# Attention kernel on Trainium2: rope and normalisation moved on GpSimd, output products by halves of queries and kinds from tile 3, GpSimd waiting for VectorE in the last pair

## The chip, the cores and the metric

The kernel runs on the 8 cores of one Trainium2 chip, each core with one image of the batch and no traffic between cores. A core has TensorE (PE in the profile; PEld is its weight load), VectorE (DVE), ScalarE (ACT), GpSimd (POOL), and a queue that issues DMAs (SP). The metric is device time in microseconds of the slowest core.

## What is computed

```python
x = x + conv(gn(x))            # gn: group norm, 32 groups; x is (8, 32, 32, 768), N = 1024 tokens
qkv = xn @ qkv_w + qkv_b       # 12 heads of 64
q, k = q * cos + rot_half(q) * sin, k * cos + rot_half(k) * sin
attn = softmax((q * SCALE) @ k.T)
out = (attn @ v) @ proj_w + proj_b
```

Everything is float32. The kernel reaches that precision on TensorE by splitting each operand into a rounded high part and a low part (operand minus high part), and by adding three products: high x high, high x low, low x high.

## The kernel before

Heads are worked in PAIRS = 6 pairs. A pair has four units (head 0 or 1, first or second half of 512 queries), a unit eight tiles of 128 keys, so a pair has 32 tiles. "Tile i" below means pass i of the loop over the tiles that every engine runs through in the same program, each at its own pace; pair p's loop is 32 passes. In pass i:

- TensorE makes the scores of tile i+2 (two matmuls, L1058 and L1059), jobs on the two banks `by` (maxima of scores for a later unit at L1101, the row of negated maxima at L1107, the sums of exponentials at L1111 and L1112), a share of the next pair's q, k, v projections (L996, by `X_PLAN`) and the value products of tile i (L1071, L1077).
- ScalarE makes two exponentials of tile i+2: `p_hi` (L611) and the exact one in `st` (L612); it evacuates projections (L625), casts q and k (L636), v (L643), weights (L591), and copies sums.
- VectorE makes `p_lo` (L804), the maxima (L825), the low part of v (L818), of weights (L793), of q and k (L814), adds the two products of rope (L810), closes a unit (L837, L839) and takes reciprocals (L846, L851).
- GpSimd adds up the exponentials (`acc`, L523 and L528, folded to `acc_sum` at L536), makes `sum_lo` (L541), multiplies for rope (L508, L509) and normalises attended values (`att`, L552) by reciprocals that a DMA has spread over the rows.
- SP's queue issues all DMAs in program order and waits in order too: rope's turned halves (`rot`, L350), copies of q and k to their operand buffers (L364), column sums (L376), reciprocals (L382, L387), weights (L338, L465), residuals (`res`, L428, L444), and the output (L473).

The order is written out by hand in tables of tile numbers (`ROPE`, `ROPE_ADD`, `ROUND`, `LOW`, `NORMALISE`, `SPLIT_W`). Waits are counts on semaphores; `st` has three banks, `by` two, `bx` one.

The last pair has no next projection. In its tiles TensorE does the output projection over the first four pairs instead (`OUT_PLAN`, L1014, a job being 128 output channels x 512 queries and 12 matmuls, two tiles a job, all in the one bank `bx`), which VectorE adds to the residual (L864). For this the output weights `wp` are split (ScalarE L760, GpSimd L571) by `WP_SPLIT`, and attended values into high (ScalarE L681) and low parts (VectorE L856) by `ATT_SPLIT`; the low and high parts lie in buffers that are free by then, so that the profile names them `w_hi`, `w_lo`, `xn_hi`, `q_hi`, `k_hi`, `ka`, `kb` and so on. The products over the last two pairs are the tail after the loop (`TAIL`, eight banks, evacuated at L984).

Of the kernel before, what the change touches and what calls it, by code (L numbers as in the profile page):

```python
# [12 lines left out]
N, C, H = 1024, 768, 12  # L13
D = C // H
# [63 lines left out]
NORMALISE = {22: -1, 31: 1}  # L78
# [8 lines left out]
OUT_JOBS = [(n // HALVES, n % HALVES, 0, OUT_PAIRS) for n in range(CT * HALVES)]  # L87

OUT_FIRST, OUT_PRODUCTS = 6, 3 * OUT_PAIRS
OUT_PLAN = {i: [] for i in range(TILES)}  # L90
for _n, _job in enumerate(OUT_JOBS):
    OUT_PLAN[OUT_FIRST + 2 * _n].append((_job, 0, OUT_PRODUCTS // 2))
    OUT_PLAN[OUT_FIRST + 2 * _n + 1].append((_job, OUT_PRODUCTS // 2, OUT_PRODUCTS))
# [81 lines left out]
def build(nc, xT, wqkv, bqkv, ropeT, wp, bp, out):  # L175
# [12 lines left out]
    with ExitStack() as ctx:  # L188
# [54 lines left out]
        res = [sin2[:], cos2[:], raw["v"][:], raw["q"][:], raw["k"][:], rot[:]]  # L243
# [5 lines left out]
        def att_part(t, half, low):  # L249

            if t in late_pieces:
                return late_pieces[t][low][:, half * Q:half * Q + Q]
            return pieces[low * HALVES * (LAST - 1) + HALVES * t + half]
# [80 lines left out]
        def _(sp):  # L334
# [43 lines left out]
            def spread_reciprocals(unit):  # L378
# [5 lines left out]
                if n >= 2:  # L384

                    sp.wait_ge(att_done, n - 1)
# [23 lines left out]
            for p in range(PAIRS):  # L410
# [6 lines left out]
                if nxt:  # L417
                    if p:
                        load_w("k", e)
                    load_w("v", e)  # L420
                else:
                    for t in range(len(wp_raw), CT):
# [4 lines left out]
                    for c in range(2):  # L427
# [3 lines left out]
                if nxt:  # L431
                    for half in range(HALVES):
                        rotate(e, "q", half)
                else:
                    for c in range(2, CT):
                        if c == 2:
                            sp.wait_ge(x_done, X_AT["tr", LAST, 1] + 1)
                        elif c == 3:
                            for h in range(2):
                                sp.wait_ge(set_load[h]["q"], PAIRS * SET["q"])  # L440
                                sp.wait_ge(kb_load[h], PAIRS * 16)
                        elif c == 5:
                            sp.wait_ge(wplo_done, CT)
# [804 lines left out]
```

## Time and profile before

| | us |
|---|---|
| median of 3 runs | 531.07 (530.38 to 531.15) |
| the profiled execution | 531.23 |
| its span on the slowest core (core 3) | 529.5 |
| spans of the 8 cores | 525.3 to 529.5 |
| busy: TensorE / VectorE / ScalarE / GpSimd | 477.8 / 420.1 / 348.7 / 360.4 |

The span runs from the first to the last instruction. Busy time of TensorE is modelled from overlapping matmuls, so the distance between two starts says more than the length of one. A number in brackets at the end of a timeline row is the time that the engine sat idle before it, and what ended that.

### The profile page before, as it was taken

The numbers are of one execution on the slowest core, as the hardware profiler recorded it, in microseconds if no ns is written. First come the engines' busy times: TensorE is split into PE (matmuls) and PEld (weight loads), VectorE is DVE, ScalarE is ACT, GpSimd is POOL, SyncE is SP. The second block draws the span as 40 slices with busy tenths as digits, with TensorE's granted clock in tenths as the row PEclk, the third lists the DMA queues.
The fourth block names the chain that finished last, engine by engine and source line by source line (L and its number), as shares of the span: only waits on it lengthen the run. The fifth ranks groups of instructions, "written<-read, shape, count | busy, mean of one in ns | idle before, by whom it ended". The sixth has DMA issues, their size and how long they took to land.

```text
span 529.5 us, 7023 instructions; the slowest of 8 cores (525.3 to 529.5 us)
## 1 busy us (share of the span) xinstructions
PE 477.8 (90%) x2086; PEld 371.6 (70%) x2086; DVE 420.1 (79%) x625; ACT 348.7 (66%) x606; POOL 360.4 (68%) x271
## 2 busy tenths in 40 slices
PE   0399999989999999999899999999999728999997
PEld 0288578666887777887778877788777416877785
DVE  5666579988788988779888898878898798575665
ACT  0442368878778687877788697777877928454630
POOL 5100039997769998698998599986989964535620
PEclk9999999999999999999999999999999958999999
DMA  8626721330622335214324235062145632200006
GB/s 208 199 59 141 177 71 30 81 81 21 151 70 71 87 74 121 79 40 121 71 61 110 71 89 121 21 150 70 42 107 172 132 127 107 72 4 1 20 12 238
DMA packets 24229, 48.72 MB, mean 92 GB/s; under 512 B 9344, under 2 KB 9344, under 8 KB 24192
## 3 DMA queue, kind: packets, MB, share of 16 engines
q1 hardware_dynamic: 24192, 48.28, 35.3%
q8 instruction: 17, 0.28, 0.2%
q14 instruction: 20, 0.16, 0.1%
HBM read 19.80 MB, written 3.19 MB: 43 GB/s over the span
## 4 chain that ended last, share of the span: by engine, by line
PE 66%; DVE 12%; issue 9%; ACT 8%; DMA 3%; POOL 1%; SPq 1%; ACTq 0%; DVEq 0%; POOLq 0%
PE bx L996 16%; PE by L1101 7%; PE bx L1014 7%; PE u L1077 6%; PE st L1058 6%; PE st L1059 6%; PE u L1071 6%; PE st L996 4%; DVE maxes L825 3%; DMA att<-xT 2%; ACT st L612 2%; DVE p_lo L804 2%; DVE raw_k L810 2%; PE by L1107 2%; PE st L1014 2%
## 5 line engine op out<-in xcount | busy, mean ns | idle before, releaser
L611 ACT ACTIVATE p_hi<-st 128x512 fp32r<-128x512 f32 x192 | 114.9, 598 | 86.7 <-PE st L1059 84.5
L804 DVE TENSOR_TENSOR p_lo<-st,p_hi 128x512 fp32r<-128x512 f32 x192 | 130.7, 683 | 22.6 <-ACT st L612 21.8
L528 POOL TENSOR_TENSOR acc<-acc,p_hi 128x512 f32<-128x512 f32 x92 | 126.5, 1396 | 27.8 <-ACT p_hi L611 23.1
L825 DVE TENSOR_REDUCE maxes<-by 128x1 f32<-128x512 f32 x192 | 124.7, 683 | 25.3 <-PE by L1101 25.2
L612 ACT ACTIVATE st<-st 128x512 f32<-128x512 f32 x192 | 114.5, 596 | 0.0
L523 POOL TENSOR_TENSOR acc<-p_hi 128x512 f32<-128x512 f32 x46 | 62.9, 1386 | 49.3 <-ACT p_hi L611 49.3
L1077 PE MATMUL u<-p_lo,vs 128*128 128x512 f32 x192 | 77.9, 406 | 5.2 <-DVE p_lo L804 3.7
L1071 PE MATMUL u<-p_hi,vs 128*128 128x512 f32 x192 | 77.7, 405 | 1.5 <-issue 1.5
L1058 PE MATMUL st<-qa,ka 128*128 128x512 f32 x192 | 76.2, 397 | 2.6 <-ACT qb L649 2.6
L1101 PE MATMUL by<-ka,qa 128*128 128x512 f32 x184 | 65.2, 408 | 13.6 <-DVE maxes L825 13.1
L1059 PE MATMUL st<-qb,kb 128*128 128x512 f32 x192 | 75.7, 394 | 0.0
L996 PE MATMUL bx<-xn_hi,w_hi 128*128 128x512 f32 x174 | 68.5, 394 | 0.2 <-DVE w_lo L793 0.2
L996 PE MATMUL bx<-xn_lo,w_hi 128*128 128x512 f32 x174 | 68.3, 392 | 0.0
L996 PE MATMUL bx<-xn_hi,w_lo 128*128 128x512 f32 x174 | 68.2, 392 | 0.0
L1101 PEld LDWEIGHTS by<-ka,qa 128*128 128x128 f32 x184 | 35.0, 190 | 28.5 <-DVE maxes L825 20.8
L1077 PEld LDWEIGHTS u<-p_lo,vs 128*128 128x128 f32 x192 | 36.7, 191 | 18.4 <-DVE p_lo L804 7.6
L541 POOL TENSOR_TENSOR sum_lo<-acc_sum,sum_hi 128x512 fp32r<-128x512 f32 x23 | 31.1, 1351 | 22.1 <-ACT sum_hi L677 21.8
L1058 PEld LDWEIGHTS st<-qa,ka 128*128 128x128 f32 x192 | 36.4, 190 | 11.8 <-issue 4.7
L1071 PEld LDWEIGHTS u<-p_hi,vs 128*128 128x128 f32 x192 | 36.6, 191 | 9.6 <-issue 3.2
L1059 PEld LDWEIGHTS st<-qb,kb 128*128 128x128 f32 x192 | 36.4, 189 | 8.0
L996 PEld LDWEIGHTS bx<-xn_hi,w_hi 128*128 128x128 f32 x174 | 32.7, 188 | 8.6 <-ACT raw_k L625 0.7
L996 PEld LDWEIGHTS bx<-xn_hi,w_lo 128*128 128x128 f32 x174 | 32.7, 188 | 7.1
(211 smaller groups left out, 802.8 us busy)
## 6 DMA issues: line engine op xcount, KB each, us to landing
w_raw<-wqkv SPq DMA_DIRECT2D x16, 384.0 KB, 3.7
ka<-k_hi SPq DMA_DIRECT2D x24, 256.0 KB, 4.3
att<-xT SPq DMA_DIRECT2D x6, 512.0 KB, 9.4
rot<-raw_q SPq DMA_DIRECT2D x48, 64.0 KB, 2.0
qa<-q_hi SPq DMA_DIRECT2D x12, 256.0 KB, 3.0
qb<-q_hi SPq DMA_DIRECT2D x12, 256.0 KB, 3.7
qa<-raw_q SPq DMA_DIRECT2D x12, 256.0 KB, 4.3
kb<-raw_k SPq DMA_DIRECT2D x12, 256.0 KB, 4.4
```

The source lines that it names most:

```text
L523: m = g.tensor_tensor(acc[:, j], p_hi[:, j], p_hi[:, 2 + j], ALU.add)
L528: m = g.tensor_tensor(acc[:, j], acc[:, j], p_hi[:, 2 * r + j], ALU.add)
L611: a.activation(p_hi[:, k], st[:, n % ST], ACT.Exp, scale=SCALE).then_inc(hi_done, 1)
L612: a.activation(st[:, n % ST], st[:, n % ST], ACT.Exp, scale=SCALE).then_inc(exp_done, 1)
L804: v.tensor_tensor(p_lo[:, n % (KT // 2)], st[:, n % ST], p_hi[:, i % KT], ALU.subtract).then_inc(lo_done, 1)
L825: v.tensor_reduce(maxes[:, i // 2, i % 2:i % 2 + 1], by[:, bank], AX.X, ALU.max, negate=True).then_inc(y_free[bank], 1)
L996: return t_.matmul(bank, wt[:, t * P:t * P + P], xt[:, t * N + half * Q:t * N + half * Q + Q], start=i == 0, stop=i == PROD - 1)
L1058: t_.matmul(st[:, n % ST], ka[h][:, key], qa[h][:, qs], start=True, stop=False)
L1059: t_.matmul(st[:, n % ST], kb[h][:, key], qb[h][:, qs], start=False, stop=True).then_inc(st_done, 1)
L1071: t_.matmul(u1[:], vs[h][:, k, 0:2 * D], p_hi[:, k], start=k == 0, stop=k == KT - 1)
L1077: t_.matmul(u2[:], vs[h][:, k, D:3 * D], p_lo[:, n % (KT // 2)], start=k == 0, stop=k == KT - 1).then_inc(pv_done, 1)
L1101: m = t_.matmul(by[:, bank], queries[:, qt * P:qt * P + P], keys[:, kh * Q:kh * Q + Q], start=True, stop=True)
```

## The change

The diff does these things:

1. **Rope.** `ROPE` puts GpSimd's multiplications at tiles 6 and 9 (halves of q), 14 and 18 (halves of k), where they stood at 7, 8 and both at 14. `ROPE_ADD` on VectorE goes to 8, 11, 17, 19. The low part of k (`LOW`) moves from tile 20 to 21. The DMAs of q's first half are issued before the load of the v weights.
2. **Normalisation.** Instead of one head at a time (tiles 22 and 31), a whole pair is normalised at tile 22 of the next pair, 128 rows at once. `att_done` now counts pairs.
3. **Output weights and attended values** are split earlier: weights 0 to 3 on ScalarE in tiles 27 to 30 of the pair before the last, on GpSimd from tile 29 there to tile 2 of the last pair; the first half of the queries' high parts in tile 31 and tile 0, the second half's in tiles 5 and 7; low parts one a tile in tiles 0 to 3 and 8 to 11.
4. **Output jobs** go by halves of queries (all six channels of the first half, then of the second), start at tile 3 and leave out tiles 9, 14, 19, 24, 28; the last ends with tile 31. Within a job the products go by kind: four high x high, four high x low, four low x high, each waiting only for what it reads.
5. **`GIVE_WAY`**: in tiles 1, 2, 3, 5, 9, 10, 11, 13 of the last pair GpSimd waits, ahead of its additions or weight split, until VectorE has made a given number of attended low parts.
6. On VectorE the low part of v now stands behind `p_lo`, and the residuals take other buffers and another order.

```diff
-ROPE = {7: [("q", 0)], 8: [("q", 1)], 14: [("k", 0), ("k", 1)]}
-ROPE_ADD = {10: [("q", 0)], 11: [("q", 1)], 19: [("k", 0), ("k", 1)]}
+ROPE = {6: ("q", 0), 9: ("q", 1), 14: ("k", 0), 18: ("k", 1)}
+ROPE_ADD = {8: ("q", 0), 11: ("q", 1), 17: ("k", 0), 19: ("k", 1)}
-LOW = {16: "q", 20: "k"}
+LOW = {16: "q", 21: "k"}
-NORMALISE = {22: -1, 31: 1}
+NORMALISE = 22
+OUT_TILES = [i for i in range(3, TILES) if i not in (9, 14, 19, 24, 28)]
+WP_HIGH = {(LAST - 1, 27): 0, (LAST - 1, 28): 1, (LAST - 1, 29): 2, (LAST - 1, 30): 3, (LAST, 8): 4, (LAST, 10): 5}
+WP_LOW = {(LAST - 1, 29): 0, (LAST - 1, 31): 1, (LAST, 0): 2, (LAST, 2): 3, (LAST, 8): 4, (LAST, 10): 5}
+GIVE_WAY = {1: 1, 2: 2, 3: 3, 5: 4, 9: 5, 10: 6, 11: 7, 13: 8}
...
                     if i % KT == 1 and p * UNITS + i // KT:
                         split_sum(p * UNITS + i // KT - 1)
+                    if p == LAST and i in GIVE_WAY:
+
+                        pool.wait_ge(attlo_done, GIVE_WAY[i])
                     if i % 2 and i + 1 < TILES and p * UNITS + (i + 1) // KT < LAST_UNIT:
                         add_up(p, i + 1)
...
                 for i in range(first, last):
-                    if i % 3 == 0:
-
-                        pe.wait_ge(wplo_done, job[2] + i // 3 + 1)
-                        pe.wait_ge(attlo_done, 2 * (job[2] + i // 3) + job[1] + 1)
+                    kind, t = divmod(i, OUT_PAIRS)
+                    if kind == 0:
+
+                        pe.wait_ge(wphi_done, t + 1)
+                        pe.wait_ge(atthi_done, ATT_AT[t, job[1]] + 1)
+                    elif kind == 1:
+                        pe.wait_ge(attlo_done, ATT_AT[t, job[1]] + 1)
+                    else:
+                        pe.wait_ge(wplo_done, t + 1)
                     m = out_product(i, bx[:], job)
```

GpSimd from the fold at the end of the pair before the last, before; the `xn_lo` rows are weight splits.

```order
L536 TENSOR_TENSOR acc_sum<-acc 128x512 [waits y_done0,acc_done]
L571 TENSOR_TENSOR xn_lo<-w_raw,xn_hi 128x768 [waits wphi_done]
L571 TENSOR_TENSOR xn_lo<-rot,xn_hi 128x768 [waits wphi_done]
L541 TENSOR_TENSOR sum_lo<-acc_sum,sum_hi 128x512 [waits sumhi_done]
L523 TENSOR_TENSOR acc<-p_hi 128x512 [waits fold_done,hi_done]
```

The same place after the change.

```order
L545 TENSOR_TENSOR acc_sum<-acc 128x512 [waits y_done0,acc_done]
L582 TENSOR_TENSOR xn_lo<-w_raw,xn_hi 128x768 [waits wphi_done]
L582 TENSOR_TENSOR xn_lo<-rot,xn_hi 128x768 [waits wphi_done]
L582 TENSOR_TENSOR xn_lo<-sin2,xn_hi 128x768 [waits wphi_done]
L550 TENSOR_TENSOR sum_lo<-acc_sum,sum_hi 128x512 [waits sumhi_done]
L532 TENSOR_TENSOR acc<-p_hi 128x512 [waits fold_done,hi_done,attlo_done]
L532 TENSOR_TENSOR acc<-p_hi 128x512
L582 TENSOR_TENSOR xn_lo<-cos2,xn_hi 128x768 [waits wphi_done,attlo_done]
L537 TENSOR_TENSOR acc<-acc,p_hi 128x512 [waits acc_done,hi_done,attlo_done]
```

The third weight split has come ahead of `sum_lo`, the normalisation that stood before the fold's successors is gone, and each group that follows waits for VectorE's low parts (`attlo_done`).

GpSimd in a middle pair, from k's rope to the fold, before.

```order
L536 TENSOR_TENSOR acc_sum<-acc 128x512
L508 TENSOR_TENSOR raw_k<-raw_k,cos2 128x512
L509 TENSOR_TENSOR rot<-rot,sin2 128x512
L508 TENSOR_TENSOR raw_k<-raw_k,cos2 128x512
L509 TENSOR_TENSOR rot<-rot,sin2 128x512
L541 TENSOR_TENSOR sum_lo<-acc_sum,sum_hi 128x512
L523 TENSOR_TENSOR acc<-p_hi 128x512 x2
L528 TENSOR_TENSOR acc<-acc,p_hi 128x512 x4
```

And after.

```order
L545 TENSOR_TENSOR acc_sum<-acc 128x512
L517 TENSOR_TENSOR raw_k<-raw_k,cos2 128x512
L518 TENSOR_TENSOR rot<-rot,sin2 128x512
L550 TENSOR_TENSOR sum_lo<-acc_sum,sum_hi 128x512
L532 TENSOR_TENSOR acc<-p_hi 128x512 x2
L517 TENSOR_TENSOR raw_k<-raw_k,cos2 128x512
L518 TENSOR_TENSOR rot<-rot,sin2 128x512
L537 TENSOR_TENSOR acc<-acc,p_hi 128x512 x4
```

The second half's two multiplications have moved behind `sum_lo` and the first two additions.

TensorE in tile 4 of the last pair after the change, where the program before has no output product yet.

```order
L1073 MATMUL st<-qa0,ka0 128x512 [waits lo_done]
L1074 MATMUL st<-qb0,kb0 128x512
L1122 MATMUL by<-ident_r,neg_m 128x128 [waits negm_done,y_free0]
L1086 MATMUL u1<-p_hi,vs0 128x512 [waits hi_done]
L1092 MATMUL u2<-p_lo,vs0 128x512 [waits lo_done]
L1024 MATMUL bx<-w_hi,xn_hi 128x512 [waits attlo_done] x2
L1024 MATMUL bx<-xn_hi,xn_lo 128x512 [waits wplo_done] x3
L1024 MATMUL bx<-xn_lo 128x512 [waits wplo_done]
```

The six products at its end are the second half of the first job: the last two high x low, which wait for the third and fourth low parts, and the four low x high.

## Rows read from the trace of the kernel before

**Rows 1.** Page: busy time by engine; TensorE's granted clock in 40 slices.

```profile
PE 477.8 (90%) x2086; PEld 371.6 (70%) x2086; DVE 420.1 (79%) x625; ACT 348.7 (66%) x606; POOL 360.4 (68%) x271
...
PEclk9999999999999999999999999999999958999999
```

**Rows 2.** Busy time by stretch: length, PE, PEld, DVE, ACT, POOL, clock, DMA, GB/s.

```profile
130.00:201.00 71.00, 69.53 (x311) 54.25 (x312) 60.15 (x91) 55.37 (x98) 60.36 (x44) 1.00 0.35 84
...
412.00:434.00 22.00, 9.04 (x38) 5.61 (x38) 20.10 (x17) 14.20 (x26) 19.84 (x15) 0.79 0.58 156
434.00:447.50 13.50, 11.73 (x43) 8.93 (x43) 12.21 (x20) 10.28 (x19) 4.46 (x3) 0.84 0.07 25
447.50:510.00 62.50, 61.67 (x261) 49.08 (x262) 38.97 (x65) 32.62 (x60) 31.18 (x23) 0.97 0.12 40
```

**Rows 3.** VectorE in order of time: start, length, operation.

```profile
422.05 10.56 DVE L856 TENSOR_TENSOR w_hi<-att,xn_hi 128x512 fp32r<-128x512 f32 x1
432.54 0.68 DVE L856 TENSOR_TENSOR w_lo<-att,xn_hi 128x512 fp32r<-128x512 f32 x1
```

**Rows 4.** GpSimd in order of time, the same stretch.

```profile
416.31 2.51 POOL L552 TENSOR_TENSOR att<-att,recip_b 64x512 f32<-64x512 f32 x2
...
422.38 1.27 POOL L541 TENSOR_TENSOR sum_lo<-acc_sum,sum_hi 128x512 fp32r<-128x512 f32 x1
...
429.58 2.48 POOL L528 TENSOR_TENSOR acc<-acc,p_hi 128x512 f32<-128x512 f32 x2
440.56 2.62 POOL L528 TENSOR_TENSOR acc<-acc,p_hi 128x512 f32<-128x512 f32 x2 [8.50 <-ACT p_hi L611]
```

**Rows 5.** TensorE in order of time, 433 to 448.

```profile
433.87 1.39 PE L1101 MATMUL by<-ka,qa 128*128 128x512 f32 x2 [10.88 <-DVE maxes L825]
...
438.38 0.40 PE L1058 MATMUL st<-qa,ka 128*128 128x512 f32 x1
...
440.91 0.40 PE L1014 MATMUL bx<-xn_hi 128*128 128x512 f32 x1
...
447.57 0.50 PE L1014 MATMUL bx<-xn_hi 128*128 128x512 f32 x1 [1.83 <-DVE sin L864]
```

**Rows 6.** ScalarE in order of time, 415 to 422.

```profile
415.01 0.58 ACT L667 COPY t<-u 64x512 f32<-64x512 f32 x1
...
417.71 0.84 ACT L760 CAST xn_hi<-w_raw 128x768 fp32r<-128x768 f32 x1
418.44 0.84 ACT L760 CAST xn_hi<-rot 128x768 fp32r<-128x768 f32 x1
...
420.68 1.15 ACT L681 CAST xn_hi<-att 128x512 fp32r<-128x512 f32 x2
```

**Rows 7.** Pair 4, tiles 17 to 20: ScalarE's sum, then GpSimd.

```profile
386.24 0.60 ACT L677 CAST sum_hi<-acc_sum 128x512 fp32r<-128x512 f32 x1
...
388.44 1.29 POOL L508 TENSOR_TENSOR raw_k<-raw_k,cos 128x512 f32<-128x512 f32 x1 [1.32 <-DMA rot<-raw_k]
...
390.94 1.74 POOL L541 TENSOR_TENSOR sum_lo<-acc_sum,sum_hi 128x512 fp32r<-128x512 f32 x1
```

**Rows 8.** VectorE where GpSimd is busy: a group over all pairs, pair 4.

```profile
L810 DVE TENSOR_TENSOR raw_k<-raw_k,rot 128x512 f32<-128x512 f32 x10 | 14.8, 1520 | 0.0
...
372.78 1.18 DVE L810 TENSOR_TENSOR raw_q<-raw_q,rot 128x512 f32<-128x512 f32 x1
...
377.81 2.06 DVE L793 SCALAR_TENSOR_TENSOR w_lo<-w_raw,rstd,w_hi 128x768 fp32r<-128x768 f32 x1 [0.88 <-ACT w_hi L591]
...
394.35 2.37 DVE L814 TENSOR_TENSOR raw_k<-raw_k,k_hi 128x1024 fp32r<-128x1024 f32 x1 [0.52 <-ACT k_hi L636]
396.64 2.09 DVE L804 TENSOR_TENSOR p_lo<-st,p_hi 128x512 fp32r<-128x512 f32 x3
```

**Rows 9.** The start of the tail: VectorE.

```profile
508.06 0.75 DVE L864 SCALAR_TENSOR_TENSOR rot<-bx,bias_p,rot 128x512 f32<-128x512 f32 x1 [0.25 <-PE bx L1014]
509.83 0.68 DVE L958 TENSOR_TENSOR t<-u,t 64x512 f32<-64x512 f32 x1 [1.02 <-ACT t L770]
```

More of the change, by code:

```diff
@@ L252, in att_part @@
                 return late_pieces[t][low][:, half * Q:half * Q + Q]
-            return pieces[low * HALVES * (LAST - 1) + HALVES * t + half]
+            return pieces[(half * 2 + low) * (LAST - 1) + t]
         def att_hi(t, half):
@@ L426, in _ @@
                     sp.wait_ge(wplo_done, len(wp_raw))
-                    for c in range(2):
+                    for c in range(1, 3):
                         sp.dma_start(res[c], res_v[c]).then_inc(res_load[c], 16)
@@ L431, in _ @@
                 if nxt:
-                    for half in range(HALVES):
-                        rotate(e, "q", half)
-                else:
[L435 to L443, printed above, removed]
+                    rotate(e, "q", 1)
+                else:
+                    for h in range(2):
+                        sp.wait_ge(set_load[h]["q"], PAIRS * SET["q"])
+                        sp.wait_ge(kb_load[h], PAIRS * 16)
+                    for c in range(3, 5):
                         sp.dma_start(res[c], res_v[c]).then_inc(res_load[c], 16)
@@ L541, in split_sum, with normalise, normalise_pair @@
                 g.tensor_tensor(sum_lo[:], acc_sum[:], sum_hi[:], ALU.subtract).then_inc(sumlo_done, 1)
[L543 to L552 removed]
+            def normalise(pair, rows, cols):
+                for j in range(cols // Q):
+                    cut = slice(j * Q, j * Q + Q)
+                    out_att = att[rows, pair, cut]
+                    m = g.tensor_tensor(out_att, out_att, recip_b[rows, cut], ALU.mult)
                 m.then_inc(att_done, 1)
[L554 to L556 removed]
+            def normalise_pair(pair):
+                pool.wait_ge(rb_load, (2 * pair + 2) * 16)
+                pool.wait_ge(u_free, pair * UNITS + UNITS)
+                normalise(pair, slice(0, P), N)
             pool.wait_ge(gn_dve, 5)
@@ L677, in split_sum, with split_att @@
                 a.copy(sum_hi[:], acc_sum[:]).then_inc(sumhi_done, 1)
-            def split_att(t, halves=range(HALVES)):
-                for half in halves:
-                    a.copy(att_hi(t, half), att[:, t, half * Q:half * Q + Q]).then_inc(atthi_done, 1)
+            def split_att(t, half):
+                a.copy(att_hi(t, half), att[:, t, half * Q:half * Q + Q]).then_inc(atthi_done, 1)
             def round_x(t):
@@ L935, in _ @@
                         p_low(p + (i + 2) // TILES, (i + 2) % TILES)
+                    if i in turned_v:
+                        v_lo(*turned_v[i])
                     if nxt and i in splits and (splits[i], e + (splits[i] == "q")) in W_AT:
                         split_next(splits[i], e + (splits[i] == "q"))
-                    if nxt:
-                        for job in ROPE_ADD.get(i, ()):
-                            rope_add(e, *job)
+                    if nxt and i in ROPE_ADD:
+                        rope_add(e, *ROPE_ADD[i])
                     if nxt and i in LOW:
@@ L945, in _ @@
                     if p == LAST:
-                        for t in ATT_SPLIT.get(i, ()):
-                            if t == 2:
+                        for t, half in ATT_LOW.get((p, i), ()):
+                            if (t, half) == (0, 1):
                                 for h in range(2):
```

111 lines of the change are left out of this document (55 added, 56 removed).

## The prediction

> **What bounds the kernel now.** I read the page first: TensorE is busy 90% of the span, VectorE 79%, and PEclk, a row of nines, falls in slices 32 and 33 alone, about 413 to 437 us [rows 1]. The second view is busy time by stretch [rows 2]. A pair of heads takes about 71 us (130 to 201) and starts 311 matmuls in it, one every 0.23 us: the middle pairs are bound by TensorE, with gaps of a few microseconds each. The last pair is different. From 412 to 434 there are 38 matmuls, 8.7 us of work in 22 us; from 434 to 447.5 there are 43, 9.9 in 13.5; from 447.5 to 510 there are 261, 60.0 in 62.5. So the last pair loses 13.3 + 3.6 + 2.5 = 19.4 us, two thirds of it in its first 22.
>
> Then the timelines of 405 to 460. One VectorE subtraction, the low part of the first attended piece, takes 10.56 us where its sister takes 0.68 [rows 3]. During it GpSimd runs seven operations without a pause, from 422.38 to 432.06, and then waits for ScalarE; the subtraction ends 0.55 us after GpSimd stops [rows 4]. TensorE stands still for 10.88 us, waiting for the row maximum queued behind the subtraction [rows 5]. The granted clock is 0.79 and 0.84 in these two stretches, which means that TensorE ran at its lower level, 1.2 instead of 2.4 GHz, for part of them, after it had stood still; at 447.57 it waits once more, 1.83 us, for a bank that VectorE clears late.
>
> **What a blocked VectorE operation costs.** Elsewhere an operation of VectorE that reads two operands from SBUF and meets a busy GpSimd waits until GpSimd's current operation ends: 2.06 us instead of 1.01 at 377.81, 1.18 instead of 0.68 at 372.78 [rows 8]. The next GpSimd operation is the one that is stretched then, to 1.74 instead of 1.26 (390.94) [rows 7]. The price is 0.2 to 1.3 us; over all pairs the ten adds of k average 1.52 us, so they can't have lost many turns. The case of 422.05 is the only long one. The Trainium skill ("SBUF — State Buffer", Who interferes with whom) says that whichever of the two issues first holds the shared pair for its whole instruction and the other blocks. The ordinary cases agree; the 10.56 us spans seven instructions and does not.
>
> **Part 1, GpSimd gives way.** In the last pair GpSimd now waits, at eight tiles, until VectorE has made a given number of low parts; it can keep VectorE out for at most the operations between two such waits (1.25 + 2.5 us). Queued behind these waits are only its own running sums and two weight splits. I walk through the tiles with durations from [rows 3, 4, 6]: on VectorE a maximum or a p_lo costs 0.60, an attended low part 0.60, closing a unit 1.3; on ScalarE a tile's two exponentials 1.0, a 768-column cast 0.73, a 512-column one 0.55.
> ScalarE first. It reaches the closing copy of the old unit at 415.01. Two weight casts and two attended casts now stand ahead of it (two further weight casts fall mostly into its idle time before 409.7): 2 x 0.73 + 2 x 0.55 = 2.5 us, so the copy moves to 417.5. VectorE closes the unit by 419.4, does two maxima, one p_lo, the v low part and the first attended low part by 422.4. GpSimd at that moment has just finished its third weight split (running sum done 416.3, as before, then 3 x 1.8) and waits for ScalarE's sum. Tile 1 ends on VectorE with a low part that meets the new running sum: 426.0. Tile 2 meets the fourth weight split, 429.6. Tile 3 meets two additions, 432.7. TensorE may do the output products of tile 3 beside this, waits for tile 4's row of maxima (431.0) and for the last low part, and ends tile 4 at 434.0. Before, tile 5 began at 438.38 [rows 5] without any output product done; now twelve of them, 12 x 0.23 = 2.7, are behind it. Lead: 4.4 + 2.7 = **7.1 us**. Bounds: 3.5 if each of four low parts loses one more GpSimd operation or the slow clock falls into tiles 4 to 8; 10.5 if none collides (VectorE's own work in tiles 0 to 3 is then the limit).
>
> **Part 2, the rest of the last pair.** The stalls of before after 438.38 are the 3.6 and 2.5 of above less some 0.6 that lie ahead of it: 5.5 us, 1.83 of them at 447.57. Low parts of the second half of the queries come one a tile in tiles 8 to 11. VectorE then has 3.9 + 2.4 + 1.8 + 3.6 us and one or two blocks of 1.3, against 9.4 us of matmuls, so 1 to 3 us of waiting appear at tiles 9 to 12. With the others unchanged I take 4.0 in all: **-1.5** (bounds -4 to +2).
>
> **Part 3, the tail.** Before, the last output job ended with tile 29. Now one ends with tile 31, after the last values product, and the first tail job wants the same bank. The evacuation takes 0.75 [rows 9] and a hand-over each way some 0.1, so TensorE waits **+0.9**. VectorE's last chain starts some 1.6 us later than before (509.83), but its first user comes 2.3 + 3.5 us after the last values product: hidden. The cover would be gone at a delay of 3 us.
>
> **Part 4, rope and normalisation in pairs 0 to 4.** Normalising a pair in two operations of 128 rows saves two operations of 64 rows, 2.5 us of GpSimd a pair (416.31) [rows 4]; nobody waits for it there, so 0. Rope of the first half of q moves to tile 6, where GpSimd sat idle waiting for that DMA: 0. The second half of q now comes behind the sum's low part and two additions: done at 373.5, VectorE wants it at 372.78 and then meets an addition, so its add ends 1.5 us later. VectorE idles 0.7 and 0.9 us before 377.81: hidden, just.
> The second half of k is the one on a path. ScalarE's sum, started at 386.24, is ready at 386.84 [rows 7]; sum_lo 1.3, two additions 2.5, rope 2.5 end at 393.1, where before rope started with its DMA at 388.44 and ended at 390.98 [rows 7]. VectorE waits, then loses one operation, and the add ends at 395.0 instead of 393.2; the cast of k [rows 8] and the next exponential shift by 1.8. But k's low part (2.37 us at 394.35) now stands behind the p_lo that TensorE waits for, so that p_lo ends at 397.85 instead of 397.3. That is +0.5 in pair 4. The adds of k there cost 2.41 for two, less than the 2 x 1.52 of the group, so that in the other pairs less is left to lose: I take +0.3 as the mean. Less 0.2 a pair for the v split at 377.81, which now loses 0.7 instead of 1.05: 5 x 0.1, about **+0.4** (bounds -3 to +5; -3 if the low part's new place is worth the whole gap of that tile, +5 if 1 us a pair stays).
>
> **Sum.** -7.1 - 1.5 + 0.9 + 0.4 = -7.3. The profiled run took 531.23 us for a span of 529.5; less 7.3 that is 523.9, and it lies 0.16 above the median of three, so I say **524.0 us**.
>
> **The rivals.**
> A. The handshake takes the block's place: the extra ScalarE work ahead of the unit's close, two blocked low parts more and lower clock in tiles 0 to 8 eat half. For it: VectorE is the limit there (20.1 of 22 us) and TensorE is still half idle, which is where the clock fell. Lead 3.5 instead of 7.1: 527.6.
> B. The low parts miss GpSimd's operations, and tiles 9 to 12 have no stall: lead 10, part 2 -2.5: 520.
> C, slower. The long block moves into the middle pairs. The add of k's second half is released by the end of GpSimd's rope, with four additions and a fold, 6.3 us, queued behind it without a give-way. If VectorE loses all five as it did at 422.05, 5.0 us more per pair come on k's path: 524 + 5 x 5 = 549. It decides from two such blocks on (7.1 / 5.0 = 1.4). Against it: the mean of 1.52 us over the ten adds of k [rows 8], which one lost turn explains.
> D. The change doesn't free VectorE: what held it was not GpSimd's chain. Then the block of 10 us stays while the tiles around it move: 524 + 10 = 534. Against it: the subtraction ends with the chain [rows 3, 4]. The Trainium skill ("SBUF — State Buffer", Who interferes with whom) makes one instruction the longest that a side is kept out; by that rule the chain could not have done it, and this rival would be the case.
>
> **How the numbers follow.** Forecast (521.5 to 526.5) 0.58, A (to 530) 0.20, B 0.13, C 0.06, D 0.03. Differences under 0.2%, 1 us, can't be told from none here. A small piece of A lies within it. Faster 0.88, same 0.03, slower 0.09. The range runs from B's centre to A's far side: 519.5 to 529.5, leaving out about 0.17.
>
> **What would show it.** No VectorE subtraction over 3.5 us in the last pair; GpSimd idle for VectorE before its additions in tiles 1 to 3; no TensorE gap over 4 us between 412 and 434; the first output product at about 428 instead of 440.91; a gap of 0.9 us ahead of the tail; in pairs 1 to 4, p_lo after the k cast within 1 us of before. A TensorE gap of 2 us or more at tile 23 in each pair would make part 4 wrong, and a last pair that starts level but has over 12 us of idle TensorE would make part 1 wrong.

## The result and the profile after

The changed kernel takes **538.58 us** (median of 4 runs, 537.70 to 539.41), the kernel before in the same comparison 530.73 (529.78 to 531.15). The ratio is 1.0149, 95% interval 1.0127 to 1.0170: 7.9 us slower, where 7 us less was forecast. The span of the profiled execution is 537.5 us on the slowest core, core 3; before it was 529.5, on core 3 as well.

The page of the kernel after. TensorE is busy for 2.6 us more than before, and the low clock of slices 32 and 33 is gone but for one eight [rows 1]; VectorE and GpSimd have less to do, and the kernel is slower all the same.

```profile
PE 480.4 (89%) x2086; PEld 369.2 (69%) x2086; DVE 413.1 (77%) x625; ACT 349.0 (65%) x606; POOL 345.1 (64%) x261
...
PEclk9999999999999999999999999999999989999999
```

To see which part of the span moved, I take the start of the first scores matmul of each pair from the trace of all eight cores. Pairs 0 to 4 last from the first such start to that of pair 5, the rest from there to the end of the span; each number of the two last columns is the median over eight cores. The first two rows of this table are the result, the others anticipate the experiments. Times are medians of the fast runs alone: in a few runs of e3, e4, e6, e10 and e11 the cores of one die, or both, showed a lower granted clock and took some per cent longer.

| kernel | time, us | pairs 0 to 4 | last pair and tail |
|---|---|---|---|
| before | 530.7 | 347.1 | 116.6 |
| after | 538.6 | 358.0 | 114.1 |
| rope undone (e1) | 527.4 | 346.4 | 115.3 |
| rope alone, in the kernel before (e2) | 536.0 | 358.3 | 110.5 |
| only k's rope undone (e3) | 528.8 | 347.5 | 114.1 |
| k's low part back at tile 20 (e4) | 539.7 | 358.4 | 115.1 |
| before, one wait more (e5) | 524.5 | 346.7 | 111.4 |
| rope undone, no waits of GpSimd (e6) | 527.8 | 346.3 | 114.6 |
| rope undone, output tiles 6 to 29 (e7) | 524.3 | 346.1 | 111.7 |
| k's products early, adds apart (e10) | 526.8 | 345.1 | 114.8 |
| load of q weights later (e11) | 535.5 | 355.0 | 113.8 |
| e7 with casts later (e12) | 522.5 | 346.5 | 107.9 |
| e12 with k's adds apart (e13) | 518.9 | 344.1 | 108.4 |
| e13 without waits (e14) | 519.4 | 344.3 | 107.9 |

Kernels whose last pair is the same code (after, e1, e3, e4, e6, e10, e11, the waits of e6 apart) lie between 113.8 and 115.3 there: I take that as the noise of the column. So the change lost 10.9 us in the pairs where +0.4 was forecast, and won 2.5 (3.8 on core 3) where 7.7 was.

The timeline of pair 4 after, core 3: GpSimd, VectorE, ScalarE, TensorE, each in order of time (columns: start, length, operation; in brackets what the engine waited for). It answers to [rows 7, 8].

```profile
398.16 2.98 POOL L532 TENSOR_TENSOR acc<-p_hi 128x512 f32<-128x512 f32 x2
401.12 1.27 POOL L517 TENSOR_TENSOR raw_k<-raw_k,cos 128x512 f32<-128x512 f32 x1
402.35 1.29 POOL L518 TENSOR_TENSOR rot<-rot,sin 128x512 f32<-128x512 f32 x1
...
403.75 1.69 DVE L822 TENSOR_TENSOR raw_k<-raw_k,rot 128x512 f32<-128x512 f32 x1 [2.39 <-POOL rot L518]
405.36 0.68 DVE L816 TENSOR_TENSOR p_lo<-st,p_hi 128x512 fp32r<-128x512 f32 x1
...
405.47 1.05 ACT L651 CAST k_hi<-raw_k 128x1024 fp32r<-128x1024 f32 x1 [3.13 <-DVE raw_k L822]
...
406.09 0.51 PE L1092 MATMUL u<-p_lo,vs 128*128 128x512 f32 x1 [0.60 <-DVE p_lo L816]
...
408.41 0.50 PE L1092 MATMUL u<-p_lo,vs 128*128 128x512 f32 x1 [0.64 <-DVE p_lo L816]
```

The second half of k's rope ends on GpSimd at 403.64, 51.9 us after the pair's start (351.77); before it was 390.98 - 341.8 = 49.2. VectorE idles 2.39 us for it, then its add loses a turn to GpSimd's next addition (1.69 us instead of 0.68). Two things stand behind that add: the `p_lo` at 405.36, for which TensorE waits 0.60 us, and ScalarE's cast of k with the exponentials after it, for whose `p_lo` TensorE waits 0.64 more.

Pair 3, which has a load that pair 4 has not: SP's queue, then GpSimd, then TensorE.

```profile
316.69 0.33 SPq L347 DMA_DIRECT2D w_raw<-wqkv  x1
317.13 2.36 SPq L359 DMA_DIRECT2D rot<-raw_k  x4
...
321.57 2.29 POOL L517 TENSOR_TENSOR raw_k<-raw_k,cos 128x512 f32<-128x512 f32 x1 [3.77 <-DMA rot<-raw_k]
...
330.50 1.29 POOL L518 TENSOR_TENSOR rot<-rot,sin 128x512 f32<-128x512 f32 x1
...
329.06 0.63 PE L1122 MATMUL by<-ident_r,neg_m 128*128 128x128 f32 x4 [0.89 <-DVE neg_m L844]
334.25 0.50 PE L1092 MATMUL u<-p_lo,vs 128*128 128x512 f32 x1 [0.81 <-DVE p_lo L816]
336.56 0.50 PE L1092 MATMUL u<-p_lo,vs 128*128 128x512 f32 x1 [0.66 <-DVE p_lo L816]
```

Here GpSimd waits 3.77 us for the turned first half, whose DMAs stand behind the load, and everything behind is later: rope ends 53.2 us after the pair's start (331.79 - 278.6), and a third gap is there, at the row of maxima.

The last pair after: VectorE's low parts, GpSimd, TensorE's waits. It answers to [rows 3, 4, 5].

```profile
436.19 1.67 DVE L867 TENSOR_TENSOR xn_lo<-att,xn_hi 128x512 fp32r<-128x512 f32 x1
439.58 1.76 DVE L867 TENSOR_TENSOR w_hi<-att,xn_hi 128x512 fp32r<-128x512 f32 x1
...
441.42 2.50 POOL L537 TENSOR_TENSOR acc<-acc,p_hi 128x512 f32<-128x512 f32 x2 [0.63 <-DVE w_hi L867]
...
430.75 0.47 PE L1086 MATMUL u<-p_hi,vs 128*128 128x512 f32 x1 [3.34 <-issue]
...
442.88 0.63 PE L1122 MATMUL by<-ident_r,neg_m 128*128 128x128 f32 x4 [0.94 <-DVE neg_m L844]
...
467.23 0.96 PE L1024 MATMUL bx<-xn_hi 128*128 128x512 f32 x3 [1.51 <-DVE raw_q L875]
...
497.11 0.47 PE L1086 MATMUL u<-p_hi,vs 128*128 128x512 f32 x1 [1.02 <-DVE cos L875]
...
506.37 0.50 PE L1024 MATMUL bx<-w_hi,xn_hi 128*128 128x512 f32 x1 [1.13 <-DVE raw_q L875]
517.30 0.47 PE L1024 MATMUL bx<-qa,xn_hi 128*128 128x512 f32 x1 [0.94 <-DVE rot L875]
```

No low part of an attended piece lasts over 1.81 us on any core; the block of 10.56 us is gone. Later there are waits of 0.9 to 1.5 us which the kernel before did not have, most of them put down to L875, the evacuation of an output job.

### The profile page after: what moved, and what is told of

It is laid out like the page before. It is cut to its first block, busy times and chain, and to the rows that moved or that the text cites. A ratio compares the mean times of both kernels' runs of the same rounds, so it can differ in the third digit from the quotient of the medians.

```text
span 537.5 us, 7009 instructions; the slowest of 8 cores (532.5 to 537.5 us)
## 1 busy us (share of the span) xinstructions
PE 480.4 (89%) x2086; PEld 369.2 (69%) x2086; DVE 413.1 (77%) x625; ACT 349.0 (65%) x606; POOL 345.1 (64%) x261
## 4 chain that ended last, share of the span: by engine, by line
PE 47%; DVE 15%; POOL 14%; issue 10%; ACT 8%; DMA 4%; SPq 2%; ACTq 0%; DVEq 0%; POOLq 0%
PE bx L1006 10%; PE bx L1024 5%; PE by L1116 4%; PE st L1006 4%; PE st L1073 4%; PE u L1092 4%; DVE maxes L837 4%; PE st L1074 4%; POOL acc L532 4%; PE u L1086 4%; POOL rot L518 3%; DMA att<-xT 2%; ACT p_hi L626 2%; DVE w_lo L805 2%; ACT st L627 2%
## 5 line engine op out<-in xcount | busy, mean ns | idle before, releaser
L537 POOL TENSOR_TENSOR acc<-acc,p_hi 128x512 f32<-128x512 f32 x92 | 128.6, 1418 | 21.0 <-ACT p_hi L626 17.6
L550 POOL TENSOR_TENSOR sum_lo<-acc_sum,sum_hi 128x512 fp32r<-128x512 f32 x23 | 29.7, 1292 | 56.9 <-ACT sum_hi L692 56.9
L545 POOL TENSOR_TENSOR acc_sum<-acc 128x512 f32<-128x512 f32 x23 | 35.0, 1524 | 3.9 <-PE by L1127 2.2
```

The lines of the kernel that those rows point to most:

```text
L537: m = g.tensor_tensor(acc[:, j], acc[:, j], p_hi[:, 2 * r + j], ALU.add)
```

## Experiments

**Which part lost the time: rope undone, and rope alone.** e1 is the changed kernel with this, and SyncE's order of q's rotations, as before; e2 puts the same three edits, the other way round, into the kernel before.

```diff
-ROPE = {6: ("q", 0), 9: ("q", 1), 14: ("k", 0), 18: ("k", 1)}
-ROPE_ADD = {8: ("q", 0), 11: ("q", 1), 17: ("k", 0), 19: ("k", 1)}
-LOW = {16: "q", 21: "k"}
+ROPE = {7: [("q", 0)], 8: [("q", 1)], 14: [("k", 0), ("k", 1)]}
+ROPE_ADD = {10: [("q", 0)], 11: [("q", 1)], 19: [("k", 0), ("k", 1)]}
+LOW = {16: "q", 20: "k"}
```

> The changed kernel with the placing of rope undone (tiles of the products and adds, the tile of k's low part, and SyncE's order of the rotations), everything else as changed: normalising by pairs, the v low part behind p_lo, the new last pair. Theory (late k): the 11.7 us that pairs 0 to 4 lost all come from rope, so about 527 us, with pair lengths back within 0.4 us of the kernel before. Rival 1 (other edits of the middle pairs, normalising in one piece of 2.5 us or the v low part's new place): stays above 536. Rival 2 (half and half): 531 to 534.

> The kernel before with only the new placing of rope (the same three edits as above, done here instead of undone). Theory (late k): 530.7 + 11.7 = about 542.5 us, with gaps of TensorE at tiles 20, 22 and 23 in pairs 1 to 3. Rival (the loss needs the other edits, as GpSimd's queue also holds the normalising of tile 31 here): under 536.

e1: 527.4 us, ratio to the kernel before 0.9948 (0.9932 to 0.9964); e2: 536.0, 1.0108 (1.0081 to 1.0135). In pairs 0 to 4 both do what the theory says, to 0.7 us: 346.4 and 358.3. Normalising by pairs and the v low part's new place cost nothing. But e2 came out 6.5 us under its expectation, 6.1 of it in its last pair (110.5 instead of 116.6), whose code is untouched. Core 5 of e2, GpSimd and VectorE, where the long block had been:

```profile
431.70 1.84 POOL L571 TENSOR_TENSOR xn_lo<-rot,xn_hi 128x768 fp32r<-128x768 f32 x1
433.50 1.72 POOL L541 TENSOR_TENSOR sum_lo<-acc_sum,sum_hi 128x512 fp32r<-128x512 f32 x1
...
433.33 0.75 DVE L856 TENSOR_TENSOR w_hi<-att,xn_hi 128x512 fp32r<-128x512 f32 x1
```

The same subtraction, in the same order of the same operations, gets its turn as soon as the one operation that it met has ended. So the block can go without any of the change's new waits.

**Which part of rope.**

```diff
 # e3: k as before, q as changed
+ROPE = {6: [("q", 0)], 9: [("q", 1)], 14: [("k", 0), ("k", 1)]}
+ROPE_ADD = {8: [("q", 0)], 11: [("q", 1)], 19: [("k", 0), ("k", 1)]}
+LOW = {16: "q", 20: "k"}
 # e4: the changed kernel with this alone
+LOW = {16: "q", 20: "k"}
 # e10: as e3, but adds and low part of k as changed
+ROPE_ADD = {8: [("q", 0)], 11: [("q", 1)], 17: [("k", 0)], 19: [("k", 1)]}
+LOW = {16: "q", 21: "k"}
```

> The changed kernel with k's rope as before (both halves at tile 14, adds at 19, low part at 20) and q's rope as changed. Theory (late k): the second half of k behind the sum's low part and two additions is all of the loss: 527 to 529 us. Rival (q's second half, whose products now stand behind the sum's low part and two additions of tile 9 too, carries half of it): 532 to 534. Rival (GpSimd collides more wherever its work is spread): over 535.

> The changed kernel with only k's low part moved back from tile 21 to tile 20, so ahead of the p_lo that TensorE waits for at values of tile 22. Theory (late k, p_lo on the path): slower by 1.3 us a pair at most, 539 to 545, since the low part of 1.3 us then stands before p_lo. Rival (the low part itself is late for the next pair's operands and its place at 21 is what costs): faster, 533 to 537.

> The changed kernel with both halves of k's rope products back at tile 14 (ahead of the sum's low part), while its two adds stay apart (tiles 17 and 19) and k's low part stays at 21. Theory 1 (what costs is that the products of the second half stand behind the sum's low part and two additions in GpSimd's queue): 527 to 529.5 us, as with all of k put back (528.9). Theory 2 (it is the adds: each, released by GpSimd's own end, loses a turn of 1.0 us on VectorE): 533 or more.

e3: 528.8 us; q's new place is 1.1 us of the 10.9 (347.5 against 346.4), k's the rest. e4: 539.7 us, 1.1 above the changed kernel, but pairs 0 to 4 are within 0.4 of it: the time lies at the lower end of the first theory's range without the loss in each pair that the theory wanted, and the low part's place is nearly free. e10: 526.8 us, ratio 0.9938 (0.9917 to 0.9959), pairs 0 to 4 at 345.1, shorter than before the change although q is in its new place. GpSimd, then VectorE, pair 3, core 4:

```profile
318.72 1.30 POOL L518 TENSOR_TENSOR rot<-rot,sin 128x512 f32<-128x512 f32 x1
319.98 1.28 POOL L550 TENSOR_TENSOR sum_lo<-acc_sum,sum_hi 128x512 fp32r<-128x512 f32 x1
...
316.93 0.68 DVE L822 TENSOR_TENSOR raw_k<-raw_k,rot 128x512 f32<-128x512 f32 x1
...
320.12 1.69 DVE L822 TENSOR_TENSOR raw_k<-raw_k,rot 128x512 f32<-128x512 f32 x1
```

The second add still loses its turn (1.69 us), and the pairs are short all the same. Lost turns were nothing new either. The ten adds of k in the kernel before, core 3, with the shortest, median and longest in ns:

```profile
L810 DVE TENSOR_TENSOR raw_k<-raw_k,rot x10: 712/1774/1790, 109.9 to 391.5; 128x512 f32<-128x512 f32 x10
```

What cost 12.9 us (358.0 to 345.1) was that the second half's products stood behind `sum_lo` and two additions. A lost turn by itself is refuted as the cause; how much its 1.0 us adds where the add is late as well, no run separates.

**Why pairs 1 to 3 lost more than pair 4.** e11 issues one DMA later in the changed kernel.

```diff
-                if nxt and e + 1 < PAIRS:
-                    load_w("q", e + 1)
                 if nxt:
                     rotate(e, "k", 0)
                 sums_to_columns(p * UNITS)
                 if nxt:
                     rotate(e, "k", 1)
+                    if e + 1 < PAIRS:
+                        load_w("q", e + 1)
```

> The changed kernel with one DMA moved: the load of the next q weights is issued behind the two rotations of k instead of ahead of them. Theory 1 (in pairs 1 to 3 that load, which pair 4 does not have, delays the first rotation of k and so the whole chain; I read the added wait as 1.1 to 1.3 us and it is why those pairs lost 2.5 to 3.5 us and pair 4 only 1.7): 3 x 1.1 to 1.3 less, 534.5 to 535.5 us. Theory 2 (the rotation is released by ScalarE's late copy of k and the load costs it nothing): 538 to 539.

e11: 535.5 us, ratio 1.0096 (1.0066 to 1.0125). Pairs 1 to 3 went from 73.2, 73.0, 72.8 us to 72.0, 71.9, 71.9, which is pair 4's 71.9. SP's queue and GpSimd in its pair 3, core 3:

```profile
308.64 2.38 SPq L359 DMA_DIRECT2D rot<-raw_k  x4
...
312.51 1.29 POOL L517 TENSOR_TENSOR raw_k<-raw_k,cos 128x512 f32<-128x512 f32 x1 [0.45 <-DMA rot<-raw_k]
```

The wait for the turned half is 0.45 instead of 3.77 us, and the gap at the row of maxima is gone. So the place of one load in a queue was worth 3.0 of the 10.9 us. The load costs this only in company. Pair 0 has it too and takes 67.2 us with the load in either place. In e10 it stands where it stood, GpSimd waits 3.7 to 4.1 us for the turned half in pairs 1 to 3 (core 3), and the pairs are short: there, no product of the second half stands behind `sum_lo` and the additions.

**The last pair: are GpSimd's waits what helps?** e5 adds one wait to the kernel before. e6 takes all eight out of e1.

```diff
 # e5
+                    if (p, i) == (LAST, 1):
+                        pool.wait_ge(attlo_done, 2)
                     if i % 2 and i + 1 < TILES and p * UNITS + (i + 1) // KT < LAST_UNIT:
                         add_up(p, i + 1)
 # e6
-GIVE_WAY = {1: 1, 2: 2, 3: 3, 5: 4, 9: 5, 10: 6, 11: 7, 13: 8}
+GIVE_WAY = {}
```

> The kernel before with one line more: in the last pair, at tile 1, GpSimd waits until VectorE has made both low parts of the first attended piece, ahead of its additions. Nothing else of the change. Theory 1 (the long block is the only thing worth removing in the last pair, and the old order of the rest of that pair was the better one): the stretch from the start of pair 5 to the end of the span falls from 117.6 us to about 111, as it did in the run where rope alone was moved and the block did not occur; so 530.4 - 6.5 = about 524 us, faster than the changed kernel with rope undone (527.4). Theory 2 (the gain of the last pair needs the many small steps of the change, one low part a tile): 527 or more.

> The changed kernel with rope undone (527.4 us) and GpSimd's eight waits for VectorE taken out; the spread low parts, the output plan and the weight splits stay. Theory 1 (the waits are what keeps the long block away): a VectorE low part of 8 to 10 us comes back in tile 0 or 1 and the time is 532 to 536 us. Theory 2 (the block is an accident of phase that any shift removes, and the waits cost GpSimd idle time for nothing): 526 to 528 us, no VectorE low part over 3 us.

e5: 524.5 us, ratio 0.9894 (0.9871 to 0.9918). e6: 527.8 us, 0.4 from e1, which can't be told from none, and no low part over 1.8 us. In e5, core 3:

```profile
418.42 1.83 POOL L573 TENSOR_TENSOR xn_lo<-rot,xn_hi 128x768 fp32r<-128x768 f32 x1
420.22 1.27 POOL L541 TENSOR_TENSOR sum_lo<-acc_sum,sum_hi 128x512 fp32r<-128x512 f32 x1
422.73 2.51 POOL L523 TENSOR_TENSOR acc<-p_hi 128x512 f32<-128x512 f32 x2 [1.23 <-DVE w_lo L858]
...
419.89 2.16 DVE L858 TENSOR_TENSOR w_hi<-att,xn_hi 128x512 fp32r<-128x512 f32 x1
```

VectorE had lost its turn to `sum_lo` here too, and the wait ended it: 2.16 us. So where the block is on its way, one wait is worth 5.2 us (116.6 to 111.4); where the order is another, all eight are worth nothing. Without a block the old last pair takes 110.5 to 111.4 us, and the changed one 113.8 to 115.3: the rest of the new order costs some 3 us. Much of that is there by tile 5, which begins 17.5 us after the pair's start in e5 and 22.2 in the changed kernel (medians of the cores): 4.7 us later, for 2.7 us of output products done.

**Where the new last pair loses.** e7 is e1 with other output tiles; e12 is e7 with the first casts behind the close of the old unit, the low parts one tile later, and two of the waits adapted.

```diff
 # e7
-OUT_TILES = [i for i in range(3, TILES) if i not in (9, 14, 19, 24, 28)]
+OUT_TILES = list(range(6, 30))
 # e12
-ATT_HIGH = {(LAST - 1, 31): ((0, 0), (1, 0)), (LAST, 0): ((2, 0), (3, 0)), (LAST, 5): ((0, 1), (1, 1)),
+ATT_HIGH = {(LAST, 0): ((0, 0), (1, 0)), (LAST, 2): ((2, 0), (3, 0)), (LAST, 5): ((0, 1), (1, 1)),
...
-ATT_LOW = {(LAST, 0): ((0, 0),), (LAST, 1): ((1, 0),), (LAST, 2): ((2, 0),), (LAST, 3): ((3, 0),),
+ATT_LOW = {(LAST, 1): ((0, 0),), (LAST, 2): ((1, 0),), (LAST, 3): ((2, 0),), (LAST, 4): ((3, 0),),
...
-GIVE_WAY = {1: 1, 2: 2, 3: 3, 5: 4, 9: 5, 10: 6, 11: 7, 13: 8}
+GIVE_WAY = {1: 1, 3: 2, 5: 4, 9: 5, 10: 6, 11: 7, 13: 8}
```

> The changed kernel with rope undone and the output products on tiles 6 to 29, as before, instead of 3 to 31 with five left out; the jobs' new order and the waits stay. Theory 1 (the early start is worth 2.7 us of otherwise idle TensorE, against a tail wait of 1.2 us and gaps of 1.7 at tile 24 that the new plan brings): within 1 us of 527.4, the tail wait and the gap at tile 24 gone and tiles 3 to 5 no shorter. Theory 2 (the early start is worth its whole 2.7 us and the gaps have other causes): 529 or more. Theory 3 (the spread over the coincidences at unit starts is the loss of parts 2 and 3): 525 or less.

> The version with rope undone and output products on tiles 6 to 29 (524.25 us), with the first four casts of attended pieces moved from just ahead of the old unit's close to behind it (tiles 0 and 2), the low parts and two of GpSimd's waits moved with them. Theory (those casts delay the close of the unit by 1.1 us, and TensorE's 4.2 us gap at the start of the last pair holds that): the gap falls to about 3.1, the time to 523 to 523.5. Rival (low parts then come later and the row of maxima of tile 4 waits as long): 524 to 525. Rival (the long block returns): over 530.

e7: 524.3 us, 3.1 under e1, theory 3: the tail's wait and that of tile 24 are gone, and the output products taken out of tiles 3 to 5 are hardly missed: tile 5 begins 1.6 us sooner (20.6 us after the pair's start instead of 22.2, medians of the cores) for 2.7 us of products left for later. e12: 522.5 us, ratio 0.9851 (0.9828 to 0.9874), more than expected; its column is 3.8 us shorter than e7's and its pairs 0 to 4 are 0.4 longer, in one profiled run of each, while the medians of all runs differ by 1.8. What it is worth lies between the two. TensorE in e7, core 3:

```profile
415.13 0.77 PE L1087 MATMUL u<-p_hi,vs 128*128 128x512 f32 x1 [3.33 <-issue]
...
427.26 0.63 PE L1123 MATMUL by<-ident_r,neg_m 128*128 128x128 f32 x4 [2.34 <-DVE neg_m L844]
```

and in e12:

```profile
414.47 0.76 PE L1087 MATMUL u<-p_hi,vs 128*128 128x512 f32 x1 [2.32 <-issue]
...
425.06 0.63 PE L1123 MATMUL by<-ident_r,neg_m 128*128 128x128 f32 x4 [2.04 <-DVE neg_m L844]
```

Against the pair's start (408.00 and 408.39) the first use of the closed unit comes 1.05 us sooner, the row of maxima 2.6 us. The first is the two casts that stood directly ahead of the unit's closing copy on ScalarE. The rest came with the other two casts, the low parts and the waits, which e12 moved together; no run separates them.

**All of it together.** e13 is e12 with k's adds and low part as in the changed kernel, e14 is e13 with `GIVE_WAY = {}`.

```diff
-ROPE_ADD = {10: [("q", 0)], 11: [("q", 1)], 19: [("k", 0), ("k", 1)]}
+ROPE_ADD = {10: [("q", 0)], 11: [("q", 1)], 17: [("k", 0)], 19: [("k", 1)]}
-LOW = {16: "q", 20: "k"}
+LOW = {16: "q", 21: "k"}
```

> The last version (rope undone, output products on tiles 6 to 29, casts behind the close of the old unit; 522.5 us) with k's two adds kept apart as in the changed kernel (17 and 19, low part at 21), the products of both halves at tile 14. Theory (the run with early k products and apart adds had pairs 0 to 4 at 345.1 us although q's new place costs about 1.1; with q as before they come to 344 to 345, against 346.5): 520.5 to 521.5 us. Rival (adds apart are worth nothing, the difference was chance): 522 to 523.

> The combined version without GpSimd's waits for VectorE. Theory 1 (the block hangs on a narrow phase that this order doesn't meet, and elsewhere VectorE gets its turn after one operation): within 1 us of the combined version. Theory 2 (the waits keep it away here, where a low part of the first piece is issued behind GpSimd's weight splits as in the kernel before): a low part of 5 to 10 us comes back and the time is 525 to 530.

e13: **518.9 us**, ratio 0.9796 (0.9779 to 0.9814), the best of all, 1.6 us under the lower end expected. Pairs 0 to 4 take 344.1 us as forecast; the last pair's column does not explain the rest. e14: 519.4 us, 0.9794 (0.9778 to 0.9809), the same.

**How VectorE loses its turn.** Two probes stand alone: a common start, eight GpSimd additions without a pause (subtractions in the second), and a VectorE subtraction after spacers that grow from trial to trial.

```diff
+CHAIN = (768, 512, 512, 512, 768, 768, 512, 512)
...
+for n, size in enumerate(CHAIN):
+    nc.gpsimd.tensor_tensor(acc[n][:, 0:size], xs[:, 0, 0:size], xs[:, 1, 0:size],
+                            ALU.add).then_inc(pool_op, 1)
...
+for size in spacers(k):
...
+    nc.vector.tensor_copy(ps[:, 0:size], ps[:, 0:size]).then_inc(space_op, 1)
+nc.vector.tensor_tensor(low[:], xs[:, 0, 0:512], high[:], ALU.subtract).then_inc(dve_op, 1)
```

> A kernel of its own that computes nothing of the reference: 48 times, after a common start, GpSimd runs eight additions in a row without a wait (768, 512, 512, 512, 768, 768, 512, 512 columns, both operands in SBUF), and VectorE, after a spacer that grows by 40 columns from one trial to the next, one subtraction of 512 columns with both operands in SBUF. Theory 1 (the long block is a matter of phase alone, met 0.35 us ahead of the end of GpSimd's first operation): one or two trials of 48 show a subtraction of 8 to 11 us, the others 0.7 to 2.5. Theory 2 (it needs something else of the kernel as well): none over 2.6 us.

> A kernel of its own that computes nothing of the reference: as the first probe, but the start of VectorE's subtraction moves by 6 columns from trial to trial through the stretch that the first one had jumped over (0.27 to 0.51 us ahead of the end of GpSimd's first addition, where the long block of the kernel before began), GpSimd's operations read and write float32r as the weight splits do, and 54 trials more have a VectorE operation that reads PSUM and SBUF just ahead. In the last 7 trials the subtraction waits for the semaphore of one of GpSimd's own operations. Theory 1 (a narrow phase makes the long block): a few trials over 8 us. Theory 2 (the turn is always given after one operation): all within the rest of one operation plus 0.55 us. Of the last 7, by the adds of k in the changed kernel: 1.7 us each, against 0.68 unhindered, for six of them, and 0.68 where the chain is at its end.

Three of the first probe's rows on VectorE, core 0, GpSimd's 768-column operation being about to end:

```profile
304.16 1.05 DVE L89 TENSOR_TENSOR low<-xs,high 128x512 fp32r<-128x512 f32 x1
...
378.35 0.68 DVE L89 TENSOR_TENSOR low<-xs,high 128x512 fp32r<-128x512 f32 x1
390.70 1.78 DVE L89 TENSOR_TENSOR low<-xs,high 128x512 fp32r<-128x512 f32 x1
```

Trial by trial the length falls with the rest of GpSimd's operation, to 0.68, and then jumps to 1.78, as VectorE is just too late and waits out the next one of 1.26. Over both probes, 48 + 108 phases on each of eight cores, the longest is 2.26 us: the turn is always given after one operation, also in the stretch where the kernel's block began. And where VectorE is released by GpSimd's own semaphore, all seven times, on each core, it is too late; core 3:

```profile
1359.92 1.66 DVE L91 TENSOR_TENSOR low<-xs,high 128x512 fp32r<-128x512 f32 x1 [11.78 <-POOL acc L71]
1373.37 2.20 DVE L91 TENSOR_TENSOR low<-xs,high 128x512 fp32r<-128x512 f32 x1 [11.78 <-POOL acc L71]
```

1.66 us with a 512-column operation next, 2.20 with one of 768. (The last of the seven had one more operation after it, so the 0.68 expected there could not come.)

The Trainium skill ("SBUF — State Buffer", Who interferes with whom) says that of the two engines the one that issues first keeps the other out for its whole instruction. The prediction took this to mean that one instruction is the longest that a side is kept out. Both probes bear that out: a subtraction that gets the turn takes the rest of GpSimd's operation plus 0.54 to 0.55 us. The block in the kernel does not, so I shifted it there, in the kernel before.

```diff
                             pool.wait_ge(wphi_done, t + 1)
+                            if t == 1:
+                                g.memset(gdev[:, 0:1], 0.0)
                             g.tensor_tensor(xn_lo[:, t * C:t * C + C], wp_raw[t % len(wp_raw)], xn_hi[:, t * C:t * C + C],
                                             ALU.subtract).then_inc(wplo_done, 1)
```

(e16 has a second memset.)

> The kernel before with one GpSimd operation of some 0.1 us (a memset of one column that nothing reads) ahead of the second weight split of the last pair, so that the low part that was blocked for 10.56 us is issued about 0.46 instead of 0.36 us ahead of the end of that split. Theory 1 (narrow phase): no block, a low part of 1.0 us, about 524.5 us. Theory 2 (the chain of seven operations makes it, whatever the phase): a block of 10 us again, 530 us.

> The same with two such memsets, some 0.2 us, so that the low part is issued about 0.56 us ahead of the end of the split. Theory 1: no block, a low part of 1.1 us, about 524.5 us. Theory 2: the block again, 530 us. If one shift keeps the block and two remove it, the phase is wider than 0.1 us.

The times are 530.7 and 530.0 us, as theory 2 says, and it is not theory 2: the slowest core sets the time, and the cores differ. In e15 cores 1, 3, 5, 6 and 7 have the block, in e16 cores 0, 3, 4, 5 and 7; the others don't, and their spans are 519.3 to 523.4 us, those of the blocked 524.6 to 529.9. Core 4 of e15, GpSimd, VectorE:

```profile
420.18 1.84 POOL L573 TENSOR_TENSOR xn_lo<-rot,xn_hi 128x768 fp32r<-128x768 f32 x1
...
421.78 0.80 DVE L858 TENSOR_TENSOR w_hi<-att,xn_hi 128x512 fp32r<-128x512 f32 x1
```

and core 5:

```profile
419.50 1.87 POOL L573 TENSOR_TENSOR xn_lo<-rot,xn_hi 128x768 fp32r<-128x768 f32 x1
421.31 1.30 POOL L541 TENSOR_TENSOR sum_lo<-acc_sum,sum_hi 128x512 fp32r<-128x512 f32 x1
...
420.95 10.60 DVE L858 TENSOR_TENSOR w_hi<-att,xn_hi 128x512 fp32r<-128x512 f32 x1
```

On core 4 the subtraction starts 0.24 us ahead of the end of GpSimd's operation, on core 5 0.42. Over the five kernels in which this instruction stands in this place (before, e2, e5, e15, e16; 40 cores) it starts 0.18 to 0.28 us ahead on 15, and all get their turn; 0.30 to 0.43 ahead on 25, and all lose it, at once and for as long as GpSimd goes on. Nothing lies between. So at this place the phase goes with the outcome without an exception, on cores that run the same program, though it is not enough, since the probe at the same phases gives the turn. What else it takes is open. The 0.46 and 0.56 us aimed at were reached on no core, so what happens beyond 0.43 was not tested.

## Why the prediction was wrong

It was wrong in sign: 524.0 forecast, 538.6 measured, outside 519.5 to 529.5. Step by step:

- **Part 4, rope in pairs 0 to 4, is the step that failed**: +0.4 us, with an upper bound of 5, measured +10.9. Three things were wrong in it. First, I walked through pair 4 only and took that the other pairs had "less left to lose". Pairs 0 to 3 have one DMA more, the load of the next q weights, ahead of k's rotations; with the second half late it costs pairs 1 to 3 0.9 to 1.2 us each (e11). I had not counted that queue. Second, in pair 4 itself the chain came out within 0.5 us of the walk (the add ended 53.7 us after the pair's start, walked 53.2), but I let it reach TensorE at one place, +0.5. It reached it at two: I had overlooked the `p_lo` that stands directly behind the late add on VectorE. The pair grew by 1.7 us. Third, I read the mean of 1.52 us of the ten adds of k as few lost turns. Against 0.68 unhindered it means many: their median is 1.77, and on core 3 seven of the ten had lost one already. It said nothing of whether the path has room. In the changed kernel each add took 1.7 at most; the loss was in what queued up behind 2.4 us of idle VectorE. A smaller term, q's second half, was put at 0 as hidden and cost 1.1 us (e3 against e1).
- The sign that I named, a TensorE gap of 2 us at tile 23, was too coarse: three gaps of 0.7 to 0.9 did it.
- **Part 1**: a lead of 7.1 us by tile 5, and on core 3 it was there: the fifth tile begins 22.2 us after the pair's start (445.79 - 423.63) instead of 26.5 before (438.38 - 411.9), 4.3 sooner, and 12 products (2.7) are done: 7.0. The first output product came 16.3 us after the pair's start, which is 428.2 on the clock of before, forecast 428. Low parts that lost a turn took 1.67 and 1.76. GpSimd idled for VectorE once (0.63 us), in tile 3, and not in tiles 1 and 2. Its reason was half wrong: e6 and e14 show that the waits do nothing in this order; what the forecast counted as the work of the waits was the absence of the block.
- **Part 2**: -1.5, bounds -4 to +2. On core 3 the last pair won 3.8 in all; with a lead of 7.0, parts 2 and 3 together cost +3.2, where -0.6 was forecast. Of that the tail is 0.9 to 1.2, so part 2 came to +2.0 or a little more, at its bound. (This is one core, and the column's noise is 1.5 us.) Its gaps are evacuations queued behind low parts (467.23, 506.37) and tile 24, which does no output product while its unit closes. e7 bears it out: other output tiles win 3.6 us in that column.
- **Part 3**: +0.9, measured 0.94 in the bracket at 517.30.
- **Rivals A and B** were sizes of part 1; both lie far from the result, and the lead came out at the forecast.
- **Rival C** had the right pairs, the right chain and the wrong mechanism: the time was slower through lateness, not through a block; no add of k was blocked for more than one operation. The lateness of k was priced in the forecast, so no rival stood for it, and the chance of slower, 0.09, was much too small.
- **Rival D** is refuted in that the block left, and e5 ended it by a pause of GpSimd alone. It is half right in its doubt: the chain alone doesn't make the block.
- **The sum** has two slips that change nothing: part 4's 5 x 0.1 is 0.5, and a profiled run above the median lowers the forecast. Put right it gives 523.9.

## What to carry to other kernels

An operation with several users is late for each of them: list what stands behind it on its own engine, not only what its semaphore releases, and walk through the pair with the longest DMA queue, not the handiest. Work put where an engine "has time" may stand ahead of a short step that everyone waits for: two casts ahead of a unit's close held it back by 1.05 us, and moving them, two more casts and the low parts back by a tile or two won 1.8 us. When a large gain hangs on a stall that you can't explain, look whether anything else would have removed it: one wait in the kernel before brought 5.8 us without the rest of the change.

## What the runs showed of the hardware

- In 156 phases of the probes on eight cores, a VectorE subtraction with both operands in SBUF that meets GpSimd waits for the rest of one operation and no more (2.26 us at the longest). Released by GpSimd's own semaphore, with more work queued there, it came too late in all seven trials on each core and took 1.66 us instead of 0.68 (2.20 before an operation of 768 columns).
- At one place of this kernel such an instruction was kept out until GpSimd paused, on all 25 cores on which it started 0.30 to 0.43 us ahead of the end of GpSimd's operation: for seven operations, 10.5 to 10.6 us, and 2.1 to 2.2 us where a wait stopped GpSimd (e5). On the 15 cores on which it started 0.18 to 0.28 us ahead it got the next turn. Two cores of one run of the same program fall on different sides; why the probe doesn't show it is open.
